# Reordering the vector engine's queue around routing, the way back and the row maxima of a two-layer gated attention and expert kernel

## What was changed

Five places of program order change, and one wait is moved. On VectorE, at the start of the expert stage, the low part of tile 0's rows goes ahead of the moments of the last block; that of tile 1 ahead of the placing of block 2; the second choice and the placing of the last block move forward by parts of one tile. The search for the way back, two pieces in two tiles, becomes four pieces in four tiles. In the second attention the row maxima of the second head group go ahead of the low part of the turned rows. On GpSimd (and for its high part on ScalarE) one weight unit is split ahead of the scatter of block 1 instead of behind it. On TensorE the row scores wait for the first part of the exponential alone, and the rest of the scores (`row_rest`) for both parts.

```diff
--- before.py
+++ after.py
@@ -83,7 +83,7 @@
 
 HID, HT, XT, YT = (0, 1), 2, 3, 7
 FIRST_MAX = (DEN, TURN)
-UNITS_AT = {2: (0, 1), 3: (2, 3), 4: (4, 5, 6), 5: (7, 8), 6: (9,), 7: (10, LAST_UNIT)}
+UNITS_AT = {2: (0, 1), 3: (2, 3), 4: (4, 5, 6), 5: (7, 8), 6: (9, 10), 7: (LAST_UNIT,)}
 UNITS_HERE = (3, 8)
 LAST_TURNS = ((1, BL - 2), (1, BL - 1), (2, 0), (2, 1))
 
@@ -823,6 +823,8 @@
 
                 if g:
                     pe.wait_ge(restmax, G * i + 1)
+                if i:
+                    pe.wait_ge(prob[1], 2 * G * (i - 1) + 2 * (g + 1))
                 for t in range(NT):
                     o = bank[:, LAST_KEYS, t * RL:(t + 1) * RL]
                     mb = mbias[:, i * NT + t, KM:KEYS].unsqueeze(2).to_broadcast([P, KL, HG])
@@ -862,7 +864,7 @@
                     return
                 b = i // NB
                 pe.wait_ge(q_high, G * i + g + 1)
-                pe.wait_ge(prob[1], 2 * G * (i - 1) + 2 * (g + 1))
+                pe.wait_ge(prob[1], 2 * G * (i - 1) + 2 * g + 1)
                 mb = mbias[:, i * NT:(i + 1) * NT, 0:KM].unsqueeze(3).to_broadcast([P, NT, KM, 2])
                 for c in range(PAIRS):
                     if g:
@@ -1468,8 +1470,8 @@
                 if key == (1, 1):
                     scatter(0)
                     split_unit(next(units))
+                    split_unit(next(units))
             scatter(1)
-            split_unit(next(units))
             split_unit(next(units))
             rsqrt(1, BL - 1)
             scatter(2)
@@ -1772,22 +1774,35 @@
                 for n in (2, 1):
                     link(v.tensor_tensor(apart[:, n], apart[:, n], apart[:, n - 1], ALU.subtract))
 
-            def find_back(n):
+            def back_parts(n):
 
                 half = AT // 2
                 tiles = slice(n * half, (n + 1) * half)
                 far = wide_tab[:, 0:2 * half * NX].rearrange("p (c t e) -> p c t e", c=2, e=NX)
                 at_sum = 2 * half * NX
-                near, past, edge = (wide_tab[:, at_sum + m * 2 * half:at_sum + (m + 1) * 2 * half]
-                                    .rearrange("p (c t) -> p c t", c=2) for m in range(3))
+                return half, tiles, far, [wide_tab[:, at_sum + m * 2 * half:at_sum + (m + 1) * 2 * half]
+                                          .rearrange("p (c t) -> p c t", c=2) for m in range(3)]
+
+            def of_choice(n, dst, by):
+
+                half, tiles, far, sums = back_parts(n)
+                for c in range(2):
+                    link(v.tensor_tensor(far[:, c], one[:, c, tiles],
+                                         by.unsqueeze(1).to_broadcast([P, half, NX]), ALU.mult))
+                link(v.tensor_reduce(dst, far, AX.X, ALU.add))
+
+            def find_shifts(n):
+
+                half, tiles, far, (near, past, edge) = back_parts(n)
                 if n:
                     link(v.tensor_tensor(apart[:, 0], apart[:, 0], apart[:, 1], ALU.add))
-                for dst, by in ((near, apart[:, 0]), (past, apart[:, n + 1]),
-                                (edge, rows_more[:, n * NX:(n + 1) * NX])):
-                    for c in range(2):
-                        link(v.tensor_tensor(far[:, c], one[:, c, tiles],
-                                             by.unsqueeze(1).to_broadcast([P, half, NX]), ALU.mult))
-                    link(v.tensor_reduce(dst, far, AX.X, ALU.add))
+                of_choice(n, near, apart[:, 0])
+                of_choice(n, past, apart[:, n + 1])
+
+            def find_back(n):
+
+                half, tiles, far, (near, past, edge) = back_parts(n)
+                of_choice(n, edge, rows_more[:, n * NX:(n + 1) * NX])
                 link(v.tensor_tensor(edge, place[:, :, tiles], edge, ALU.is_ge))
                 link(v.tensor_tensor(past, past, edge, ALU.mult))
                 link(v.tensor_tensor(near, near, past, ALU.add))
@@ -2026,12 +2041,12 @@
             choose_first(BL - 2)
             add(0, BL - 1)
             choose_second(BL - 2)
-            norm_moments(1, BL - 1)
             layer1_values(0)
             rows_low_part(0)
+            norm_moments(1, BL - 1)
+            rows_low_part(1)
             place_tokens(BL - 2)
             layer1_values(1)
-            rows_low_part(1)
             normalise_rows(1, BL - 1)
             square(0)
             square(1)
@@ -2039,14 +2054,14 @@
             hidden_low(0)
             choose_first(BL - 1)
             for j in range(TILES):
-                square(j + 2)
                 if j == 0:
                     choose_second(BL - 1)
-                elif j == 1:
-                    place_tokens(BL - 1)
+                square(j + 2)
                 rows_low_part(j + 3)
                 hidden_low(j + 1)
-                if j == 1:
+                if j == 0:
+                    place_tokens(BL - 1)
+                elif j == 1:
                     plan_second()
                 elif j == 2:
                     plan_third()
@@ -2059,8 +2074,12 @@
                 elif j == FIRST + 3:
                     shifts_back()
                 elif j == FIRST + 4:
+                    find_shifts(0)
+                elif j == FIRST + 5:
                     find_back(0)
                 elif j == FIRST + 6:
+                    find_shifts(1)
+                elif j == FIRST + 7:
                     find_back(1)
                 elif j == TILES - 14:
                     mix(0, 0)
@@ -2124,10 +2143,11 @@
                 turned_low_part(3, i - 1, 0)
                 if i == 1:
                     mix(3, 1)
-                turned_low_part(3, i - 1, 1)
                 if i + 1 == BL:
+                    turned_low_part(3, i - 1, 1)
                     break
                 row_max(i + 1, 1)
+                turned_low_part(3, i - 1, 1)
                 whole_max(i + 1)
                 invert(1, i, 1)
                 normalise(1, i, 1)
```

## The computation

```python
x = x + tanh(g_xattn[0]) * attn0(layernorm(x), ctx, ctx)      # 16 heads, 10*tanh of the scores, softmax
x = x + tanh(g_ffn[0])   * experts(layernorm(x))              # sigmoid router, top 2 of 8, relu squared
x = x + tanh(g_xattn[1]) * attn1(q=layernorm(x), kv=ctx)      # 16 heads, mask per row, softmax
x = x + tanh(g_ffn[1])   * (gelu(layernorm(x) @ U1 @ V1 + b1) @ U2 @ V2 + b2)
```

## Where the time went without the edit

| what | value |
|---|---|
| time, median of 3 runs | 451.29 us (449.98 to 452.74) |
| the profiled execution | 448.79 us, span 447.0 us |
| TensorE matmul (PE) busy | 403.8 us, 90% |
| VectorE (DVE) busy | 284.0 us, 64% |
| ScalarE (ACT) busy | 204.5 us, 46% |
| GpSimd (POOL) busy | 154.7 us, 35% |
| one unit split on GpSimd (L1425) | 4 operations of 734 ns on the mean |

### Its profile

How to read it: one execution, slowest core, us unless ns; L and a number is a source line. 1 busy time by engine, 2 the same in 40 slices (tenths; PEclk the granted TensorE clock), 3 DMA queues, 4 the chain that set the end, 5 groups by cost and what they waited for, 6 DMA issues and landing times. The chain is left out here.

```text
span 447.0 us, 9209 instructions
## 1 busy us (share of the span) xinstructions
PE 403.8 (90%) x3132; PEld 292.1 (65%) x3132; DVE 284.0 (64%) x722; ACT 204.5 (46%) x331; POOL 154.7 (35%) x214
## 2 busy tenths in 40 slices
PE   6999998986888999899998999998968968999994
PEld 5665746674667998798887877655636535564442
DVE  6569786986576467644667974587787653443322
ACT  2899797611344444354444335233323222445651
POOL 1616695686259000000652110846523121203000
PEclk9999999996999999999999999999999999999999
DMA  5798303123244222322543111511000000000112
GB/s 148 203 303 262 105 2 128 45 89 120 71 142 142 72 71 73 95 71 72 148 136 95 60 37 50 158 48 48 1 1 1 1 1 0 1 1 23 36 60 71
DMA packets 35936, 35.74 MB, mean 80 GB/s; under 512 B 8932, under 2 KB 33588, under 8 KB 35892
## 3 DMA queue, kind: packets, MB, share of 16 engines
q1 hardware_dynamic: 32388, 26.76, 19.5%
q0 software_dynamic: 3072, 8.39, 6.1%
q10 hardware_dynamic: 432, 0.00, 0.1%
HBM read 22.56 MB, written 12.58 MB: 79 GB/s over the span
## 5 line engine op out<-in xcount | busy, mean ns | idle before, releaser
L955 PE MATMUL bank<-big,xt 128*128 x234 | 66.2, 421 | 8.6 <-issue 5.4
L984 PE MATMUL bank<-big,ht 128*128 x468 | 64.9, 288 | 0.0
L984 PEld LDWEIGHTS bank<-big,ht 128*128 128x128 f32 x468 | 57.9, 189 | 0.0
L955 PEld LDWEIGHTS bank<-big,xt 128*128 128x128 f32 x234 | 44.0, 197 | 19.1 <-issue 11.6
L1808 DVE TENSOR_TENSOR ur<-bank,ur 128x512 f32<-128x512 f32 x39 | 26.9, 689 | 46.4 <-ACT ur L1251 46.3
L1251 ACT ACTIVATE ur<-bank 128x512 f32<-128x512 f32 x39 | 23.3, 598 | 62.9 <-PE bank L955 62.9
L1441 POOL DMA_INDIRECT z_ring<-rows_out,back_u x16 | 15.4, 965 | 72.0 <-DMA rows_out<-yo 67.5
L1434 POOL DMA_INDIRECT rows_in<-xn,place_u x32 | 31.2, 974 | 25.9 <-DVE place_u L1693 17.4
L1396 POOL TENSOR_TENSOR veps<-mv,eps_sb 128x4 f32<-128x4 f32 x16 | 3.6, 223 | 91.5 <-DVE mv L1569 75.4
L667 PE MATMUL bank<-w_out_sb,at 128*128 128x256 f32 x128 | 30.3, 386 | 3.4 <-DVE at L1613 3.4
L1425 POOL TENSOR_TENSOR big<-unit_raw,big 128x256 fp32r<-128x256 f32 x40 | 28.0, 734 | 9.0 <-ACT big L1238 9.0
(11 more groups left out here) (283 smaller groups left out, 845.2 us busy)
## 6 DMA issues: line engine op xcount, KB each, us to landing
unit_raw<-in_w SPq DMA_DIRECT2D x24, 256.0 KB, 6.0
xg<-rows_in SPq DMA_DIRECT2D x39, 128.0 KB, 2.1
rows_out<-yo SPq DMA_DIRECT2D x39, 128.0 KB, 1.7
out<-xs SPq DMA_DIRECT2D x8, 256.0 KB, 2.1
xs<-in_x SPq DMA_DIRECT2D x3, 512.0 KB, 5.6
rows_in<-zeros SPq DMA_DIRECT2D x9, 128.0 KB, 4.2
mask_sb<-in_mask SPq DMA_DIRECT2D x1, 616.0 KB, 8.0
xs<-in_x SPq DMA_DIRECT2D x2, 256.0 KB, 2.9
```

Of the source, the lines that this page charges most:

```text
L955: ins = pe.matmul(bank[:, HID[j % 2], :].rearrange("p (n u) -> p n u", n=2), x_part[:, k, :], w, start=(k == term == 0), stop=(k == KE - 1 ...
L984: ins = pe.matmul(bank[:, YT, 0:E], h_part[:, cs], w, start=(c == term == 0), stop=(c == 2 * UC - 1 and term == 2), skip_group_check=True)
```

## On the chip

Run time went down by 1.5%.

The changed kernel takes 444.83 us (median of 4 runs, 443.3 to 445.65), the kernel before 451.56 us beside it (449.98 to 452.74): a ratio of 0.985 (95% interval 0.981 to 0.989), 6.8 us at that ratio. The difference of the spans, 3.1 us, is therefore read stretch by stretch and not as the result.

A forecast was written before the change was run, and what follows sets the result against it. TensorE was taken to bound the kernel where the change acts. Gains of 1.4 + 1.1 + 1.8 + 2.8 + 3.6, about 10.7 us, less 1 us for GpSimd's extra unit, gave 441.6 us (range 438.0 to 446.0).

The forecast's parts named there:

- 3 in block 2: Second attention, block 2: with row maxima ahead of the low part, the inverse and all behind it come 3 us earlier.
- 0.6 in block 1: Second attention, block 1: gain counted as only 0.6 us, because the mixing holds VectorE there.
- 1.4 + 1.1 + 1.8 + 2.8: Gains in us: earlier first product, shorter wait at 120.53, two slow-clock stretches (1.3 and 0.5), and way back.
- GpSimd's extra unit: Before the scatter: four times 734 ns exceeds GpSimd's 2.38 us wait and delays a normalisation, costing 1 us.
- tile 3's wait behind the last block's second choice: Start of the experts, at 120.53: a 1.32 us wait; with that choice ahead of the square about 1.1 us go.
- The fall of the clock behind that wait: Start of the experts: the later pause shrinks too far for the slow clock that followed it, about 1.3 us.
- The earlier fall: Start of the experts: slow matmuls behind the earlier of two pauses, of which perhaps 0.5 us goes.
- I expect 2.8 us of it to go: Way back: three first products wait 3.0 us in all for a low part; search in four pieces removes 2.8 us.

## Review

### Why the prediction was right or wrong

The forecast was 441.6 us (438.0 to 446.0) and faster with 0.92; measured were 444.83 us, 6.7 below the kernel before where 9.7 were forecast. The direction and the range held, the size was too large by 3 us.

**The main cause** of the gain is the second attention: row maxima ahead of the low part, and row scores that wait for the exponential's first part alone. With this part alone the kernel was faster by a ratio of 0.991 (0.985 to 0.996), 4.2 us, and in each of the five profiles that hold it the second group of block 2 came 3.1 us earlier, while the two profiles of the expert stage's part without it show none of that. The forecast counted 3.6 us (3 in block 2, 0.6 in block 1); the profiles show 4.1 to 4.3. The mechanism was as forecast: VectorE stood idle while later work could have gone first. One reading was too generous: of the 3.42 us of idle time the scores were ready for about 1.9 only, as their matmuls ended near 361.1. The row scores, which now start 1.22 us earlier (at 358.24 instead of 359.46, with equal times ahead of them), give the first 1.2 of the 3.1 us, the order of VectorE's operations the rest; the two were not timed apart. The other 2.6 of the 6.8 us measured are assigned by no run, as the intervals of this part and of the whole change overlap.

**The start of the experts and the way back** were to give 1.4 + 1.1 + 1.8 + 2.8, 7.1 us, less 1 us for GpSimd's extra unit. Up to tile 5 about 5 us were counted (with the 0.7 us wait for the last placing); 4.76 came in the changed kernel, and 3.99 to 5.60 in the profiles of other kernels with this part. That the total fits is partly luck, as its terms do not:

- The low part of tile 0 moved ahead of the moments was to bring the first product 1.4 us earlier; it came 1.80 us earlier against the matmuls ahead of it.
- Of tile 3's wait behind the last block's second choice 1.1 us were to go. The wait stayed (1.40 us, before 1.32); what went was a wait of 0.63 us ahead of the choice's matmuls, and only 0.4 us came of it.
- The fall of the clock behind that wait, counted with 1.3 us, did vanish: tile 3's product took 1.65 instead of 2.69 us, and from there to tile 5 it was 2.5 us less, the 0.7 us of the placing included. But it was to vanish because this wait shrinks, and this wait did not; that the 0.63 us ahead of it made the difference is not shown.
- The earlier fall, counted with half a microsecond, stayed: the two first products took 5.21 us, before 5.15.

From there on the forecast failed, at three steps.

- The way back was counted with two waits of 1.05 and 1.24 us, both to vanish. The first went. At the second, TensorE now waited 0.57 us for the rows' transfer and 0.50 us more, and the tile took as long as before (4.94 us, 4.87 before). In one of the six profiles with four pieces, that of the changed kernel with the weight unit put back, it took 4.0. The step "I expect 2.8 us of it to go" was too large by about a microsecond.
- The extra unit was counted with 1 us, for a scatter and a normalisation that GpSimd's work would delay. It cost 1.71 us up to the last projection of the first attention, and putting it back removed just that; by tile 5 0.9 us of the difference were left. GpSimd was not the one that was late, since it still waited 1.28 us before the scatter. The unit runs beside VectorE's choices of block 1: four of their operations on two tiles grew, the largest from 0.19 to 0.65 us, by 1.6 us together. The Trainium skill, in "SBUF — State Buffer", "Who interferes with whom", says that a VectorE instruction with two SBUF inputs contends with a GpSimd instruction that reads SBUF; these rows agree.
- The sum had no term for what TensorE meets when it comes earlier. At tile 6 it waited 2.11 us for the rows' transfer instead of 1.24, the clock fell behind that wait, and 1.7 us of the lead went by tile 8. The transfer follows TensorE's own earlier work, the second product of tile 1, after 8.8 to 9.2 us in every profile, as in SyncE's queue the load stands behind a store and three writes of zeros. So the wait had to grow when the work in between came sooner (no run tried another order of that queue); it alone cost about 0.85 us, as the profile shows in which the clock held there (the expert stage's part with a pause of the second attention filled). With the pause filled by matmuls on zeros the clock held too, and the lead was lost all the same to waits for the next tiles' rows (0.44 and 0.51 us), in that one execution.

**Where the rest went.** The expert stage's part alone started the second attention 3.9 us ahead and ended 1.3 us ahead, and timed it was no faster (ratio 1.000, 0.996 to 1.004). In its profile the 2.6 us were lost in one place: behind TensorE's 2.14 us pause in block 1 of the second attention, in which it waits for the row maxima that it turns next, the clock fell, and a projection of 3.72 us took 6.10. In the changed kernel it was 6.63 us behind a pause of 2.49. With that pause filled by matmuls on zeros, the projection took 3.72 us and the expert part was faster by 0.991 (0.988 to 0.994), although the clock fell in the next block instead. The granted clock of the runs behind the ratios says the same of more than the profiled executions: 0.974 on the mean for the expert part alone, beside 0.982 for the kernel before, and 0.981 beside 0.980 with the pause filled. By an estimate from these numbers, if TensorE worked all through the time at the lower clock, 0.008 of a span of 450 us is 3.6 us, about the lead that got lost. So gains ahead of this pause are real, and the lower clock takes them back, not in every execution: with the weight unit put back, the projection took 3.72 us behind an unfilled pause of 2.11 us. Why the clock falls in one execution and not in another stays open, and so does what a fill is worth in the changed kernel: with this pause and that of tile 6 filled, its runs had a higher granted clock (0.987 against 0.981) and no better time (ratios of 0.988 and 0.985, with overlapping intervals).

### What to carry to other kernels

A wait that is removed from a busy engine is worth only what the next wait in its queue lets through: after finding an idle bracket, look for the next transfer or engine that the earlier work will now wait for, through the queue that issues the transfer, and count with that floor. Order an engine's queue by when the inputs are ready, not by the order of the computation: the maxima that VectorE could have taken in its 3.42 us of idle time were the best part of this change. And do not fill a gap of GpSimd with two-input work while VectorE's short chained operations are on the path.

### What the runs showed of the hardware

- Behind pauses of TensorE of about 2.1 to 2.5 us its matmuls took 1.6 to 1.8 times as long (2.67 against 1.66 us, 6.63 against 3.72), at a granted clock of 0.54 and 0.55 against 1.00, in some executions and not in others. Of the pauses ahead of the turned maxima in block 1 of the second attention, 2.14 us in the kernel before and 2.11 us with the weight unit put back brought no fall, 2.14 us in the expert part alone a full one. At tile 6 a pause of 2.09 to 2.24 us was followed by a fall in four of five profiles, pauses of 0.51 to 1.24 us in none of three. In the three profiles where the pause ahead of the turned maxima was filled with matmuls on zeros, the projection behind it kept the higher clock. The Trainium skill's "TensorE: Matmul & The Clock Gate", in "HAM oscillation — how this bites in real kernels", tells of matmuls that start at the lower clock behind a wait for a transfer; tile 6 agrees, with the difference that not every execution shows it.
- VectorE's operations of 128 x 32 elements that read two tiles took up to 0.65 us while GpSimd worked on two-tile operations of 128 x 256, and 0.19 us when it didn't; a reduction between them, which reads one tile, took 0.19 us in both cases.
- One VectorE operation on 128 x 16 elements took 5.82 us, while GpSimd worked off 13 operations on two tiles each without a gap; in the seven other profiles it took 0.17 to 0.35 us. "SBUF — State Buffer" of the Trainium skill, in "Who interferes with whom", has the engine that comes second blocked for the other's whole instruction; here the operation lasted across many of them, once in eight profiles.
